# Keys of four head pairs projected during the first layer and kept in HBM, in a two-layer gated attention kernel

**Profiler page.** One profiled execution on the slowest core, in us unless ns is written; L12 is line 12 of the kernel. 1 busy time (PEld: TensorE's weight loads), 2 busy tenths in 40 slices (PEclk: granted clock), 3 DMA queues, 4 the chain that ended last, 5 costly groups with the idle time before them and its releaser, 6 DMA issues.

```text
span 1189.9 us, 18716 instructions
## 1 busy us (share of the span) xinstructions
PE 1153.3 (97%) x6534; PEld 1003.4 (84%) x6534; DVE 796.8 (67%) x1878; ACT 461.0 (39%) x1091; POOL 301.3 (25%) x173
## 2 busy tenths in 40 slices
PE   7799899999999999999999999999999997999998
PEld 6678688888888888888888888888888885888886
DVE  7878766666666666666666666666666677777775
ACT  6513443434333443444433443434343334222221
POOL 2302232313222323313132323313132221221221
PEclk9999999999999999999999999999999999999999
DMA  7301011201010101201010101111010001322211
GB/s 281 91 2 36 18 34 52 66 22 53 22 53 22 53 22 53 71 26 53 22 53 22 53 22 53 55 42 53 22 53 22 27 27 53 107 106 106 90 69 71
DMA packets 20036, 64.19 MB, mean 54 GB/s; under 512 B 3104, under 2 KB 5152, under 8 KB 19888
## 3 DMA queue, kind: packets, MB, share of 16 engines
q1 hardware_dynamic: 20016, 63.94, 16.4%
HBM read 61.83 MB, written 2.10 MB: 54 GB/s over the span
## 4 chain that ended last, share of the span: by engine, by line
PE 89%; DVE 8%; issue 1%; ACT 1%; DMA 1%; POOL 0%; SPq 0%; DVEq 0%; POOLq 0%
PE psum L998 25%; PE psum L999 25%; PE psum L1000 25%; PE psum L1164 3%; PE psum L1165 2%; PE psum L1119 2%; PE psum L1120 2%; PE psum L1108 2%; DVE xT_lo L588 1%; DVE R L588 1%; DVE stat L599 1%; DMA X<-in_x 1%; DVE X L767 1%; PE psum L1012 0%; DVE X L669 0%
## 5 line engine op out<-in xcount | busy, mean ns | idle before, releaser
L588 DVE TENSOR_TENSOR R<-psum,R 128x512 fp32r<-128x512 f32 (+1 forms) x265 | 176.0, 686 | 173.6 <-ACT R L411 173.6
L411 ACT ACTIVATE R<-psum 128x512 fp32r<-128x512 f32 (+1 forms) x265 | 150.6, 597 | 276.3 <-PE psum L1000 261.8
L357 POOL TENSOR_TENSOR R<-RAW,R 128x1024 fp32r<-128x1024 f32 x64 | 154.5, 2414 | 396.6 <-ACT R L411 396.6
L411 ACT ACTIVATE R<-RAW 128x1024 fp32r<-128x1024 f32 (+2 forms) x189 | 147.1, 793 | 226.2 <-DVE RAW L833 127.1
L998 PE MATMUL psum<-xT_hi,R 128*128 128x512 f32 x432 | 169.7, 393 | 5.0 <-DVE xT_lo L588 5.0
L999 PE MATMUL psum<-xT_lo,R 128*128 128x512 f32 x432 | 169.1, 392 | 0.0
L1000 PE MATMUL psum<-xT_hi,R 128*128 128x512 f32 x432 | 168.7, 391 | 0.0
L998 PE MATMUL psum<-R 128*128 128x512 f32 x384 | 152.0, 396 | 4.9 <-DVE R L588 3.0
L999 PE MATMUL psum<-R 128*128 128x512 f32 x384 | 150.9, 393 | 0.0
L1000 PE MATMUL psum<-R 128*128 128x512 f32 x384 | 150.0, 391 | 0.0
L532 ACT ACTIVATE RAW<-RAW,u_nmx 128x128 f32<-128x128 f32 x256 | 99.9, 391 | 127.8 <-DVE u_nmx L867 127.8
(11 more groups left out here) (120 smaller groups left out, 2109.5 us busy)
## 6 DMA issues: line engine op xcount, KB each, us to landing
RAW<-in_weights SPq DMA_DIRECT2D x64, 512.0 KB, 4.1
RAW<-in_words SPq DMA_DIRECT2D x11, 773.0 KB, 4.4
RAW<-in_scales SPq DMA_DIRECT2D x11, 768.0 KB, 5.7
RAW<-in_ctxT SPq DMA_DIRECT2D x1, 2048.0 KB, 12.0
RAW<-in_ctx SPq DMA_DIRECT2D x1, 2048.0 KB, 17.7
RAW<-in_ab SPq DMA_DIRECT2D x1, 2048.0 KB, 7.7
RAW<-in_bias SPq DMA_DIRECT2D x16, 128.0 KB, 3.8
out_x<-X SPq DMA_DIRECT2D x8, 256.0 KB, 2.1
```

Of the source, the lines that this page charges most:

```text
L357: pool.tensor_tensor(w_lo[k], RAW1[:, k * BLK:(k + 1) * BLK], w_hi[k].bitcast(F32), ALU.subtract).then_inc(w_ready[k], 1)
L411: return act.activation(o, i, ACT.Copy, **k)
L588: return dve.tensor_tensor(o, a, b.bitcast(F32), ALU.subtract)
```

**Starting point.**

| | before |
|---|---|
| time, median of 3 | 1191.36 us (1191.12 to 1193.61) |
| span of the profiled execution | 1189.9 us (its time stands in no list apart) |
| PE busy | 1153.3 us, 97% |
| DVE / ACT / POOL busy | 796.8 / 461.0 / 301.3 us |
| granted TensorE clock in the 40 slices | 9 tenths or more in each |
| DMA | 64.19 MB, 54 GB/s over the span |

**Computes.**

```python
x = x + tanh(g_xattn[0]) * L0_xattn(ctx, ctx, layernorm(x))       # 8 tiles of 128 rows, D = 512
x = x + tanh(g_ffn[0])   * L0_ffn(layernorm(x), ...)              # router over 64 experts of rank 8, top 16
x = x + tanh(g_xattn[1]) * L1_xattn(layernorm(x), ctx, mask, ...) # 32 heads of 128
x = x + tanh(g_ffn[1])   * L1_ffn(layernorm(x), ...)              # silu MLP, hidden 1376, 4-bit weights

# L1_xattn, the part that the change moves:
h_q = (rmsnorm(x) @ w_q.T); h_k = (ctx @ w_k.T); h_v = (ctx @ w_v.T)
score = softmax(where(mask, h_q @ h_k.T + position_bias, -inf)); out = x' + (score @ h_v) @ w_out.T
```

**Change tried.** The keys of head pairs 1 to 4 (16 units of 128x512) are projected in the first layer: four units ahead of the first transposes, the other twelve in steps of three matmuls put between the stages (`EARLY_STEPS`), where the warm-up transposes were. GpSimd splits the key weights of eight heads, ScalarE copies each unit out of PSUM to a buffer, and a DMA writes it to HBM. Two of the eight PSUM banks serve these units, so the stages rotate over six. In the loop over pairs 1 to 4 the key projection is gone; a DMA reads the keys back, and ScalarE and VectorE split them from SBUF. There attend stands behind the three eighths, right ahead of scores. The context's transpose comes in four parts, two ahead of x and two ahead of its second half, and is split by ScalarE (high) and VectorE (low). Pair 0 and pairs 5 to 15 go as before.

```diff
-WARM_START = 14
-WARM = {(LN1_T, 0): 32, (LN1_T, 1): 30, (CONTEXT, 0): 10, (CONTEXT, 1): 10, (LN2_T, 0): 34, (ROUTE, 0): 20}
+WARM_START = 44
 HALF_STAGES = (ROUTE, SCORES_T)
+EARLY = 4
+EARLY_TILES = 4 * EARLY
+EARLY_FIRST = 4
+EARLY_STEPS = {(LN1_T, 1): 4, (CONTEXT, 0): 6, (CONTEXT, 1): 4, (LN2_T, 0): 11, (ROUTE, 0): 5, (LN2_T, 1): 2,
+               (ROUTE, 1): 3, (EXPERTS, 0): 6, (EXPERTS, 1): 7}
...
+        kw = sb("kw", [P, 2, 2, D], F32R)
+        kraw = sb("kraw", [P, 2, D])
+        kst = sb("kst", [P, 2, HALF])
+        kd = nc.dram_tensor("k_early", (EARLY_TILES, P, HALF), F32, kind="Internal").ap()
...
         def bank(g):
-            return (7, 6)[(g - grp(LN3_T, HB)) % 2] if grp(LN3_T, HB) <= g <= LAST0 else (g + 4) % 8
+            if g < grp(LN3_T, 0):
+                return (7, 2, 3, 4, 5, 6)[g % 6]
+            if g < grp(LN3_T, HB):
+                return (3, 4, 2, 3)[g - grp(LN3_T, 0)]
+            return (7, 6)[(g - grp(LN3_T, HB)) % 2] if g <= LAST0 else (g + 4) % 8
+        def bank_before(g):
+            return max((p for p in range(g) if bank(p) == bank(g)), default=None)
+        def early_unit(n):
+            head, t = n // 2, n % 2
+            return 4 * (head // 2) + 2 * t + head % 2
+        def early_bank(n):
+            return (0, 1, 6, 7)[n] if n < EARLY_FIRST else n % 2
+        def k_count(i):
+            return i * 4 if i is 0 else (i - EARLY) * 4
...
-            for n, tiles in enumerate(X_LOADS):
-                sp.dma_start(X[:, tiles, :], x[tiles].rearrange("b p d -> p b d")).then_inc(ld_x[n], 16)
-                if n == 0:
-                    sp.dma_start(wqr, wq_r).then_inc(ld_small, 16)
-                    sp.dma_start(kyT, keysT).then_inc(ld_small, 16)
-                    sp.dma_start(par[:], small).then_inc(ld_small, 16)
-            sp.dma_start(rawT, ctxT.rearrange("(c p) t -> p c t", p=P)).then_inc(ld_ctxT, 16)
+            def early_weights(n):
+                if n >= 2:
+                    sp.wait_ge(kw_ready, n - 1)
+                p, h = 1 + n // 2, n % 2
+                at = (QK0 + h) * BLK + D
+                sp.dma_start(kraw[:, n % 2, :], weights[p, :, at:at + D]).then_inc(ld_kraw[n % 2], 16)
+            def spill(n):
+                sp.wait_ge(kst_ready, n + 1)
+                sp.dma_start(kd[early_unit(n)], kst[:, n % 2, :]).then_inc(spilled[n % 2], 16)
+            def ctxT_part(c):
+                sp.dma_start(rawT[:, c, :], ctxT[c * P:(c + 1) * P, :]).then_inc(ld_ctxT[c], 16)
+            def x_part(n):
+                sp.dma_start(X[:, X_LOADS[n], :], x[X_LOADS[n]].rearrange("b p d -> p b d")).then_inc(ld_x[n], 16)
+            early_weights(0)
+            ctxT_part(0)
+            early_weights(1)
+            ctxT_part(1)
+            x_part(0)
+            x_part(1)
+            ctxT_part(2)
+            ctxT_part(3)
+            x_part(2)
             sp.dma_start(rawC, ctx.rearrange("b p d -> p b d")).then_inc(ld_ctx, 16)
+            early_weights(2)
+            early_weights(3)
+            spill(0)
+            spill(1)
             sp.wait_ge(const_lo_v, DC)
             sp.dma_start(RAW1[:, :], ab).then_inc(ld_ab, 16)
+            spill(2)
+            spill(3)
+            early_weights(4)
+            early_weights(5)
+            spill(4)
+            spill(5)
             sp.wait_ge(const_lo_v, DC + 2)
             sp.wait_ge(const_lo, 2)
             sp.dma_start(mask8, mask.rearrange("b q k -> q b k")).then_inc(ld_mask, 16)
             sp.dma_start(nw, norm_w).then_inc(ld_mask, 16)
             sp.dma_start(bias_t, bias[0]).then_inc(ld_bias, 16)
+            spill(6)
+            early_weights(6)
+            early_weights(7)
+            for n in range(7, 12):
+                spill(n)
             sp.wait_ge(const_lo, 2 + DC)
             for k in (WV, QK0, QK1, WO):
                 sp.dma_start(RAW1[:, k * BLK:(k + 1) * BLK],
                              weights[0, :, k * BLK:(k + 1) * BLK]).then_inc(ld_w[k], 16)
-            with sp.Fori(1, PAIRS) as n:
-                for k in (WV, QK0, QK1, WO):
-                    sp.wait_ge(const_lo, 2 + DC)
-                    sp.wait_ge(w_ready[k], n)
-                    sp.dma_start(RAW1[:, k * BLK:(k + 1) * BLK],
-                                 weights[bass.ds(n, 1), :, k * BLK:(k + 1) * BLK]).then_inc(ld_w[k], 16)
+            for n in range(12, EARLY_TILES):
+                spill(n)
+            def weight_block(k, n):
+                sp.wait_ge(const_lo, 2 + DC)
+                sp.wait_ge(w_ready[k], n)
+                sp.dma_start(RAW1[:, k * BLK:(k + 1) * BLK],
+                             weights[bass.ds(n, 1), :, k * BLK:(k + 1) * BLK]).then_inc(ld_w[k], 16)
+            def bias_block(n):
                 sp.wait_ge(mask_ready, 1)
                 sp.wait_ge(bm_ready, n * 4)
                 sp.dma_start(bias_t, bias[bass.ds(n, 1)]).then_inc(ld_bias, 16)
+            def early_keys(n, u):
+                sp.wait_ge(spilled[0], 8 * EARLY_TILES)
+                sp.wait_ge(spilled[1], 8 * EARLY_TILES)
+                sp.wait_ge(k_lo_s, n * 4 + (u - 1))
+                sp.dma_start(kst[:, u % 2, :], kd[bass.ds((n - 1) * 4 + u, 1)]).then_inc(ld_k[u % 2], 16)
+            def loads(n, keys_before, keys):
+                weight_block(WV, n)
+                weight_block(QK0, n)
+                if keys_before:
+                    early_keys(n - 1, 2)
+                weight_block(QK1, n)
+                if keys_before:
+                    early_keys(n - 1, 3)
+                weight_block(WO, n)
+                if keys:
+                    early_keys(n, 0)
+                bias_block(n)
+                if keys:
+                    early_keys(n, 1)
+            loads(1, False, True)
+            with sp.Fori(2, EARLY + 1) as n:
+                loads(n, True, True)
+            loads(EARLY + 1, True, False)
+            with sp.Fori(EARLY + 2, PAIRS) as n:
+                loads(n, False, False)
...
-            inverse_root(1)
-            const_lows(2, (2, 3), lambda c: c_hi[:, 2 * c:2 * c + 2, :], lambda c: c_lo[:, 2 * c:2 * c + 2, :],
+            def early_split(n):
+                if n >= 2:
+                    pool.wait_ge(kf_done, 2 * n - 2)
+                pool.wait_ge(ld_kraw[n % 2], 16 * (n // 2) + 16)
+                pool.tensor_copy(kw[:, n % 2, 0, :], kraw[:, n % 2, :]).then_inc(kw_hi_s, 1)
+                pool.wait_ge(kw_hi_s, n + 1)
+                pool.tensor_tensor(kw[:, n % 2, 1, :], kraw[:, n % 2, :], kw[:, n % 2, 0, :].bitcast(F32),
+                                   ALU.subtract).then_inc(kw_ready, 1)
+            early_split(0)
+            early_split(1)
+            half_root(1, 0)
+            early_split(2)
+            half_root(1, 1)
+            early_split(3)
+            const_lows(DC, (2, 3), lambda c: c_hi[:, 2 * c:2 * c + 2, :], lambda c: c_lo[:, 2 * c:2 * c + 2, :],
                        lambda c: rawC[:, 2 * c:2 * c + 2, :])
             def ab_lows(chunks):
-                const_lows(2 + DC, chunks, ab_part(0), ab_part(1), lambda c: RAW1[:, c * 1024:(c + 1) * 1024])
-            ab_lows((0, 1))
+                const_lows(2 * DC, chunks, ab_part(0), ab_part(1), lambda c: RAW1[:, c * 1024:(c + 1) * 1024])
+            early_split(4)
+            early_split(5)
+            ab_lows((0,))
             half_root(2, 0)
-            ab_lows((2, 3))
+            ab_lows((1,))
+            early_split(6)
             half_root(2, 1)
+            ab_lows((2,))
+            early_split(7)
+            ab_lows((3,))
...
+            def ctxT_hi(c):
+                act.wait_ge(ld_ctxT[c], 16)
+                copy(cT_hi[:, c, :], rawT[:, c, :]).then_inc(const_hi, 1)
+            def early_out(n):
+                act.wait_ge(kf_done, n + 1)
+                if n >= 2:
+                    act.wait_ge(spilled[n % 2], 16 * (n // 2))
+                copy(kst[:, n % 2, :], PS[early_bank(n)]).then_inc(kst_ready, 1)
+            act.wait_ge(ld_small, 48)
+            act.activation(gate[:], par[:], ACT.Tanh).then_inc(gates_ready, 1)
             act.wait_ge(filled, 1)
             copy(g_hi, PS[bank(0)][:, 0:DC * NE].rearrange("p (c e) -> p c e", c=DC)).then_inc(hi0, 1)
+            for c in range(DC):
+                ctxT_hi(c)
+            normalise(1, 0)
+            early_out(0)
+            early_out(1)
             for b in range(HB):
                 hi_T(grp(LN1_T, b), b, xT_hi)
-            act.wait_ge(ld_ctxT, 16)
-            for c in range(2):
-                copy(cT_hi[:, c, :], rawT[:, c, :]).then_inc(const_hi, 1)
+            early_out(2)
+            early_out(3)
             normalise(1, 1)
             for b in range(HB, B):
                 hi_T(grp(LN1_T, b), b, xT_hi)
-            act.wait_ge(ld_ctx, 16)
-            for c in range(DC):
+            def ctx_hi(c):
+                act.wait_ge(ld_ctx, 16)
```

(166 more changed lines are left out.)

1 line of the change is left out of this document (removed).

**Forecast.** The prediction took TensorE, dense in the loop and nearly dense in the first layer, as the bound: 1191.4 - 19.3 (loop) + 19.0 (first layer) = about 1191 us, range 1183 to 1199 us.

**Outcome.** Change in run time: +3.4%.

| | before | after |
|---|---|---|
| time, median of the runs | 1192.34 us | 1231.88 us (1229.63 to 1238.43) |
| ratio to before | | 1.0335, 95% interval 1.0315 to 1.0356 |
| span of the profiled execution | 1189.9 us | 1231.9 us |
| PE busy | 1153.3 us, 97% | 1157.8 us, 94% |
| first transpose of pair 1 | 174.25 us | 205.16 us (+30.9) |

The kernel is 40 us slower, where 1183 to 1199 us was forecast. The two transposes split the loss: the first layer costs 31 us, and pairs 1 to 4, which have 192 matmuls less, take 228.5 us instead of 215.6 us, 12.9 us more. From pair 5 on a unit takes the same 13.3 or 13.6 us as before.

What follows compares the result with a forecast made beforehand.

Steps and rivals of the forecast that it cites:

- The loop's term: Loop over pairs 1 to 4: dropping the key projection, less new idle time, gives 1.2 us a unit, 19 us.
- the idle time of TensorE in each unit of pairs 1 to 4: Loop, between attend and scores: TensorE waits for VectorE's sum, estimated 1.65 us a unit with handovers and pipeline refill.
- the key projection (2.86 us a unit) leaves a dense engine: Loop: TensorE never waits there, so 2.86 us of each of 16 units, 45.8 us, leave the path.
- The first layer's term: First layer: 192 added matmuls, about 44 us, only partly filling idle and warm-up time; loop starts 19 to 20 us later.
- Its start: First layer's opening: four units ahead of the first transposes move the similarity product from 23.48 to about 31 us.
- the 13 steps of three matmuls ahead of the experts: First layer, ahead of the experts: TensorE busy for all 20 us, so 13 x 3 x 0.23 = 9 us more.
- TensorE is nearly dense: First layer, from similarity product on: second half's route comes at about 71.5 us, against 61.68 us before.
- queues of ScalarE and GpSimd: First layer: some waits of these engines on the new steps may add 1 us.
- The ways to another end: Whole kernel: quicker first transfers and splits give 1186 us; queues waiting for new steps and delaying norms give 1197 us.
- The prediction's worst case: First layer: ScalarE and GpSimd queues wait for the new steps and delay the norms further, 1197 us; no separate chance given.

**Why the prediction was wrong.**

The prediction had the change save 19 us in the loop and cost 19 to 20 us in the first layer, about 1191 us in sum. The kernel took 1231.9 us, 3.35% more than before. **The main cause is that the first layer pays 31 us for its half of the change, and that the loop, which was to repay 19 us, loses another 13 us, because VectorE's low part of the keys is held up beside GpSimd and TensorE idles and loses clock behind it.** With the first layer's half alone, and the loop as before, the kernel took 1223.6 us, 31 us more than before. With only the order on ScalarE altered, so that this low part is done before GpSimd starts, it took 1211.0 us instead of 1231.9 us.

**The loop's term had the wrong sign.** The step that failed was the idle time of TensorE in each unit of pairs 1 to 4. Right was that the key projection (2.86 us a unit) leaves a dense engine, that attend now stands right ahead of scores, and that scores wait for VectorE's sum. The idle time was put at 1.65 us a unit, with the refill of the pipeline, from the durations of the rows before. But the low part of the keys had read PSUM and SBUF, and now reads SBUF twice. Beside GpSimd's low part of a weight it took 2.45 us, where it had taken 0.69 us, and alone 0.68 us; 11 of the 16 were long. The sum stands behind it on VectorE, so TensorE idled 2.8 or 2.9 us in ten units; where the low part was short it idled 1.4 us, which with the refill is about what was forecast. The idle then brought a second cost: nine stretches of about 3.4 us at the lower clock level (1.2 GHz), where a unit takes 15.3 us, against 13.7 us for one with the same idle and the full clock. With the high part of the keys taken ahead of the weight's, so that VectorE is done before GpSimd starts, the four pairs took 203.4 us instead of 228.5 us, the clock stayed at 1.00, and the kernel took 1211.0 us. The loop then gives 12.2 us. So the collision and the clock cost 25 us; most of what still lacks to the 19 us forecast is the 4.8 us in which the first value product of each pair waits for GpSimd.

The Trainium skill says this in "SBUF — State Buffer", section "Who interferes with whom": a VectorE instruction with two inputs in SBUF contends with a GpSimd instruction that reads SBUF, while one with at most one SBUF input, outside the two-port modes, does not. The traces agree: 2.45 us with both inputs in SBUF, and 1.23 us for the reduction out of PSUM in the middle of a GpSimd instruction of the same kind, about as long as the 1.21 us elsewhere.

**The first layer's term was right in kind and 11 us too small.** Its start was forecast well: the first attention's similarity product at 32.6 us for about 31. So were the 13 steps of three matmuls ahead of the experts, 9 us on an engine with no gap. The step that failed is the one between, where "TensorE is nearly dense" was to carry the router's product of the second half to 71.5 us; it came at 83.1 us. That stretch was put at 40.5 us and took 50.5 us. TensorE's work alone fills 43.6 us of it (29.6 us before), which is more than the forecast, and 6.9 us of idle time stayed, of 8.6 us before: the new matmuls were mostly added and filled hardly any gap. So of the 11.6 us by which the router's product was late 1.6 us are the start, 3.1 us TensorE's work beyond 40.5 us, and 6.9 us its idle time. The granted clock, 0.97 against 0.96 before, does not explain it.

That gaps stayed fits the chain of VectorE, GpSimd and ScalarE ahead of the second norm, which became longer too. Three things of the trace lengthen it: the low probabilities took 6.14 us instead of 1.21 us beside GpSimd's low parts of the context, which ScalarE's new order puts there; the inverse root of the second norm waits on GpSimd behind a weight split that itself waits for TensorE; and the shift of that norm lasts 2.3 us beside GpSimd's next low part, twice (once before). The "queues of ScalarE and GpSimd" had been put at 1 us.

How much is shown of that: with GpSimd held off until the low probabilities were done they took 1.20 us, the stretch above took 3.0 to 4.6 us less (45.9 us), and the loop began 2.3 to 3.9 us earlier; on top of the reordered keys the kernel took 1206.8 us instead of 1211.0 us. With the twelve units between the stages left out and the warm-up transposes back, it took 1205.5 us instead of 1223.6 us: the opening (context and weights ahead of x, four units ahead of the first transposes, and the low probabilities beside GpSimd) costs 12 us by itself, 15 us by the trace, and the twelve units 18 us, 16 us by the trace. With two of three matmuls left out in these units, 22 us of TensorE's time, the kernel took only 7.2 us less, 1216.4 us. TensorE then waited longer, and its clock in the stretch fell to 0.79, which gave back about 5 us. So how the twelve units' cost divides between their matmuls, the inverse roots, the splits and ScalarE's copies stays open.

**The ways to another end.** The prediction's worst case, queues that delay the norms, named a part of the mechanism, with a size of 6 us (1197 us); the loss in the loop was in no case of it. It took durations from a kernel in which the engines' instructions met in another order and with other operands.

| pieces, each by a run | us |
|---|---|
| opening alone (by its trace +15) | +12 |
| the twelve units between the stages (1223.6 - 1205.5; by the traces +16) | +18 |
| pairs 1 to 4 as they would be with the keys first (203.4 - 215.6) | -12 |
| collision and lower clock in those pairs (228.5 - 203.4) | +25 |
| sum, beside the measured +40 | +43 |

The last two are taken from one profiled execution of each, and executions differ by 2 to 4 us outside these pairs; that may be the difference of 3 us.

**What to carry to other kernels.**

When an operand moves from PSUM to SBUF, price the instruction anew: look at what GpSimd does at that time, and at who waits for VectorE behind it. Work taken off a dense engine is worth only what the cycle of dependences leaves, so lay out one iteration (project, transpose, attend, sum, scores, softmax) before you count the matmuls that go. A slot that a warm-up filled is not free for work whose operands come through the same queues as the next stage's norm: here 14.0 us of TensorE's work came into a stretch with 8.6 us of idle time, and 1.7 us of that was filled.

**What the runs showed of the hardware that was not expected.**

- In three places VectorE's instructions with both inputs in SBUF ended only when GpSimd's work had, as if one had run after the other and not slower side by side: the low part of the keys, 0.68 us alone, began 0.5 us after GpSimd and ended 0.5 us behind it, and GpSimd took its usual 2.4 us; four small instructions (0.35 us each before) spread over 6.14 us until GpSimd was done, and there GpSimd's own two took 5.37 us instead of 4.77 us; a shift of 128x4 elements, 0.16 us alone, lasted 2.31 us.
- Ten idle times of TensorE of 2.8 or 2.9 us, within 229 us, were followed by nine stretches of about 3.4 us at 1.2 GHz; idle times of 1.4 us at the same places, in 203 us, by none.
